# First-layer biases as pairs of 32-row matmuls behind the second token tile

**Profile.** How to read it: one execution, slowest core, us unless ns; L and a number is a source line. 1 busy time by engine, 2 the same in 40 slices (tenths; PEclk the granted TensorE clock), 3 DMA queues, 4 the chain that set the end, 5 groups by cost and what they waited for, 6 DMA issues and landing times.

```text
span 381.4 us, 9345 instructions
## 1 busy us (share of the span) xinstructions
PE 343.9 (90%) x3784; PEld 275.8 (72%) x3784; DVE 255.2 (67%) x665; ACT 226.1 (59%) x456; POOL 202.3 (53%) x292
## 2 busy tenths in 40 slices
PE   0787989998998999999998999999998999999993
PEld 0576878767776788777876788777876788878772
DVE  4686797665666776765666786665766776566645
ACT  3886556767768413667868423667868423665570
POOL 4212777899879014787789014887789012423220
PEclk9999989999999999999999999999999999999998
DMA  7966021300100403300100403300100400000003
GB/s 235 384 188 153 4 71 44 112 0 22 28 9 18 149 3 114 110 2 8 43 6 20 148 5 112 112 0 8 47 4 21 148 4 4 0 1 2 0 2 110
DMA packets 20073, 23.36 MB, mean 61 GB/s; under 512 B 1853, under 2 KB 18365, under 8 KB 19902
## 3 DMA queue, kind: packets, MB, share of 16 engines
q1 hardware_dynamic: 19296, 22.03, 18.9%
q10 hardware_dynamic: 734, 0.74, 0.7%
HBM read 14.37 MB, written 4.19 MB: 49 GB/s over the span
## 4 chain that ended last, share of the span: by engine, by line
PE 48%; ACT 20%; DVE 19%; POOL 5%; DMA 3%; issue 2%; SPq 0%; POOLq 0%; DVEq 0%; ACTq 0%
PE bank L851 8%; ACT u_hi L438 6%; DVE u_lo L691 6%; PE bank L907 5%; PE bank L888 5%; PE bank L872 4%; PE bank L954 4%; DVE st L634 4%; PE bank L993 4%; ACT k_head L450 3%; PE bank L999 3%; PE bank L962 3%; PE bank L980 3%; ACT u_exact L438 3%; DMA tab<-in_tables 3%; PE bank L917 3%
## 5 line engine op out<-in xcount | busy, mean ns | idle before, releaser
L296 POOL TENSOR_TENSOR ve<-mv,eps 128x2 f32<-128x2 f32 x64 | 17.8, 279 | 114.2 <-DVE mv L640 113.8
L691 DVE TENSOR_TENSOR u_lo<-u_exact,u_hi 128x512 fp32r<-128x512 f32 x48 | 38.8, 822 | 37.2 <-ACT u_exact L438 37.2
L408 ACT ACTIVATE zn<-bank,rs 128x256 f32<-128x256 f32 x96 | 40.5, 478 | 36.7 <-POOL rs L298 36.4
L634 DVE BATCH_NORM_STATS2 st<-bank 128x6 f32<-128x256 f32 x96 | 36.3, 419 | 31.4 <-PE bank L962 31.4
L954 PE MATMUL bank<-w,h 128*128 128x256 f32 x192 | 56.5, 380 | 0.0
L962 PE MATMUL bank<-w,h 128*128 128x256 f32 x192 | 54.5, 379 | 0.0
L663 DVE TENSOR_TENSOR sT<-bank,const 128x512 f32<-128x512 f32 x64 | 43.2, 686 | 11.6 <-PE bank L851 11.3
L417 ACT ACTIVATE u_exact<-bank 128x256 f32<-128x256 f32 x32 | 12.3, 384 | 64.6 <-PE bank L907 64.6
L298 POOL TENSOR_TENSOR rs<-ve,minus_half 128x2 f32<-128x2 f32 x64 | 47.9, 748 | 5.0
L993 PE MATMUL bank<-u_hi,w_hi 128*128 128x512 f32 x96 | 41.6, 433 | 4.0 <-ACT u_hi L438 4.0
L438 ACT ACTIVATE u_hi<-bank,vec 128x512 fp32r<-128x512 f32 x48 | 34.9, 786 | 10.0 <-PE bank L980 9.9
(11 more groups left out here) (87 smaller groups left out, 681.3 us busy)
## 6 DMA issues: line engine op xcount, KB each, us to landing
x<-in_x SPq DMA_DIRECT2D x8, 512.0 KB, 3.5
ctx<-in_ctx SPq DMA_DIRECT2D x8, 512.0 KB, 4.7
q_two<-qT SPq DMA_DIRECT2D x64, 64.0 KB, 2.0
out<-zn SPq DMA_DIRECT2D x8, 512.0 KB, 3.9
tab<-in_tables SPq DMA_DIRECT2D x4, 512.0 KB, 10.8
q_int<-in_qweights SPq DMA_DIRECT2D x1, 1536.0 KB, 15.3
shared<-in_scales SPq DMA_DIRECT2D x2, 768.0 KB
zn<-in_bias ACTq DMA_DIRECT2D x1, 195.0 KB
```

The source lines that it names most:

```text
L408: act.activation(zn[:, s, 2 * d + i, :], bank[2 * s + d][:, i * D:(i + 1) * D], ACT.Identity, scale=rs[:, s, d, i:i + 1]).then_inc(zn_read ...
L634: dve.bn_stats(st[:, s, d, i, :], src(s, d, i)).then_inc(ln_st, 1)
L691: dve.tensor_tensor(u_lo[:, f], u_exact[:, f], u_hi[:, f].bitcast(F32), ALU.subtract).then_inc(u_lo_ready[f], 1)
```

**Timings so far.**

| what | value |
|---|---|
| time, median (range) | 383.16 us (382.07 to 385.76) |
| profiled execution: its own time / its span | 383.24 us / 381.4 us |
| mean granted TensorE clock | 0.986 |
| busy: TensorE (PE) / its weight loads (PEld) | 343.9 us (90%) / 275.8 us (72%) |
| busy: VectorE (DVE) / ScalarE (ACT) / GpSimd (POOL) | 255.2 (67%) / 226.1 (59%) / 202.3 us (53%) |
| chain that ended last, by engine | PE 48%, ACT 20%, DVE 19%, POOL 5%, DMA 3% |

**Computes.**

```python
x = x + tanh(g_xattn) * retention(layernorm(x), ctx, ctx)
h = layernorm(x)
for blk in range(3):
    i0, i1 = 2 * blk, 2 * blk + 1
    y = h @ dequant(q[i0], scale[i0]).T + bias[i0] + (h @ la[i0].T) @ lb[i0].T
    y = layernorm(y) * gamma[blk] + beta[blk]
    y = gelu(y)
    y = y @ dequant(q[i1], scale[i1]).T + bias[i1] + (y @ la[i1].T) @ lb[i1].T
    h = y + h
x = x + tanh(g_ffn) * h
```

**Change tried.** The bias matmuls leave `linear1_head`. A new tensor `bias_tiles` holds the three bf16 parts of each bias in rows 0 to 2 and again in rows 32 to 34, other rows zero; it is zeroed by GpSimd and filled by six DMAs that the sync queue issues once all three parts are ready. Behind the second `w1` matmul of token tile 1, `linear1_biases` adds all four tiles' biases in two pairs of matmuls. Each contracts over 32 rows; in a pair one uses rows 0 to 31 and writes into the first bank, the other uses rows 32 to 63 and writes into the second. `start` and `stop` move accordingly, and the first bank's event is now signalled by the last bias matmul for it.

```diff
--- before.py
+++ after.py
@@ -80,6 +80,7 @@
             return w1[:, l // 2] if l % 2 == 0 else w2[:, l // 2]
         ones = sb("ones", [P, P], BF16)
         bias_rows = sb("bias_rows", [P, BLOCKS, D], BF16)
+        bias_tiles = sb("bias_tiles", [2 * PAIR_W, BLOCKS, D], BF16)
 
         x = sb("x", [P, SLOTS, T, D])
         ctx = sb("ctx", [P, SLOTS, T, D])
@@ -147,6 +148,7 @@
         gate_tanh = sem("gate_tanh")
         eps_set, bias_mean, bias_centred = sem("eps_set"), sem("bias_mean"), sem("bias_centred")
         w1_mean, w1_centred = sem("w1_mean"), sem("w1_centred")
+        tiles_zero, bias_moved = sem("tiles_zero"), sem("bias_moved")
         bias_rounded, bias_rest, bias_set = sem("bias_rounded"), sem("bias_rest"), sem("bias_set")
         w_deq, w1_scaled, w2_scaled = sem("w_deq"), sem("w1_scaled"), sem("w2_scaled")
         lora_ps, lora_ev, w1_ready, w2_ready = sem("lora_ps"), sem("lora_ev"), sem("w1_ready"), sem("w2_ready")
@@ -242,6 +244,12 @@
                              ).then_inc(scale_in[k], 16)
             spread_half(0, 0, 1)
             spread_queries(0, 1)
+            sp.wait_ge(tiles_zero, 1)
+            sp.wait_ge(bias_set, 4)
+            for g in range(2):
+                for j in range(3):
+                    sp.dma_start(bias_tiles[PAIR_W * g + j:PAIR_W * g + j + 1],
+                                 bias_rows[PAIR_W * j:PAIR_W * j + 1]).then_inc(bias_moved, 16)
             for p in range(PAIRS - 1):
                 pair(p, True)
             pair(PAIRS - 1, False)
@@ -366,6 +374,7 @@
 
             pool.memset(minus_half[:, :], -0.5).then_inc(half_set, 1)
             pool.memset(ones[:, :], 1.0).then_inc(ones_set, 1)
+            pool.memset(bias_tiles[:, :, :].rearrange("p b d -> p (b d)"), 0.0).then_inc(tiles_zero, 1)
             pool.memset(eps[:, :], LN_EPS).then_inc(eps_set, 1)
             pool.memset(q_two[:, :, :, :, :].rearrange("p s f j n -> p (s f j n)"), 0.0).then_inc(two_zero, 1)
             pool.wait_ge(half_set, 1)
@@ -933,6 +942,22 @@
                         last = pe.transpose(bank[6 + f][:, t * P:(t + 1) * P], zn[:, 1, t, f * P:(f + 1) * P], ident)
                 last.then_inc(h_ps, 1)
 
+            def y1_slice(s, t):
+                return bank[2 * s + t // 2][:, (t % 2) * D:(t % 2 + 1) * D]
+
+            def linear1_biases(p, blk, s):
+
+                if p == 0 and blk == 0 and s == 0:
+                    pe.wait_ge(bias_moved, 16 * 6)
+                    pe.wait_ge(ones_set, 1)
+                for t in range(2):
+                    for g in range(2):
+                        rows = slice(PAIR_W * g, PAIR_W * (g + 1))
+                        done = pe.matmul(y1_slice(s, t + 2 * g), ones[rows, :], bias_tiles[rows, blk, :],
+                                         start=(t == 0 and g == 1), stop=(g == 0), skip_group_check=True)
+                        if t == 1 and g == 0:
+                            done.then_inc(y1_ps, 1)
+
             def linear1_head(p, blk, s, t):
 
                 n = (BLOCKS * p + blk) * SLOTS + s
@@ -944,24 +969,20 @@
                 elif blk > 0 and t % 2 == 0:
 
                     pe.wait_ge(h_res, NF * (n - SLOTS) + 1 + t // 2)
-                if blk == 0 and s == 0 and t == 0:
-                    pe.wait_ge(bias_set, 4)
-                    pe.wait_ge(ones_set, 1)
                 if p == 0 and s == 0 and t == 0:
                     pe.wait_ge(w1_centred, NF * (blk + 1))
-                out = bank[2 * s + t // 2][:, (t % 2) * D:(t % 2 + 1) * D]
-                pe.matmul(out, ones[:, :], bias_rows[:, blk, :], start=(t % 2 == 0), stop=False, skip_group_check=True)
-                pe.matmul(out, hT[s][:, 0, t * P:(t + 1) * P], w1[:, blk, 0, :], start=False, stop=False,
+                pe.matmul(y1_slice(s, t), hT[s][:, 0, t * P:(t + 1) * P], w1[:, blk, 0, :], start=(t == 0), stop=False,
                           skip_group_check=True)
 
             def linear1_tail(p, blk, s, t):
                 n = (BLOCKS * p + blk) * SLOTS + s
                 if blk > 0 and t == 0:
                     pe.wait_ge(h_res, NF * (n - SLOTS) + 2)
-                out = bank[2 * s + t // 2][:, (t % 2) * D:(t % 2 + 1) * D]
-                last = pe.matmul(out, hT[s][:, 1, t * P:(t + 1) * P], w1[:, blk, 1, :], start=False, stop=True,
+                last = pe.matmul(y1_slice(s, t), hT[s][:, 1, t * P:(t + 1) * P], w1[:, blk, 1, :], start=False, stop=(t >= 2),
                                  skip_group_check=True)
-                if t % 2 == 1:
+                if t == 1:
+                    linear1_biases(p, blk, s)
+                elif t == T - 1:
                     last.then_inc(y1_ps, 1)
 
             def linear1(p, blk, s, tiles=range(T)):
```

**Predicted.** TensorE was taken as busy in nearly all feed-forward stretches, with 48% of the chain of waits. Half its saving, about 1.9 us, and nothing for the queue wait or later loads gave 381.3 us, 8 times in 10 between 378.8 and 384.6.

**After the run.** New time over old: 1.0094, so slower.

| what | before | after |
|---|---|---|
| time, median of 22 runs (range) | 383.83 us (380.78 to 388.39) | 389.63 us (384.38 to 391.41) |
| ratio after / before, 95% interval | | 1.0094 (1.0058 to 1.0130) |
| profiled execution: time / span | 383.24 / 381.4 us | 384.38 / 382.6 us |
| mean granted clock of that execution | 0.986 | 0.994 |
| chain: PE / DMA / SPq | 48% / 3% / 0% | 40% / 7% / 2% |

The ratio leaves disturbed runs out; by it the change costs 3.6 us (2.2 to 5.0) of 383.8. Within the runs of one kernel the granted clock and the time go together (the changed kernel: 384.38 us at 0.994, 391.13 us at 0.965), so two single spans can only be compared where their clocks agree. The two profiled executions don't: before the change, 52 to 60 us fell to a granted clock of 0.70 and 0.87, while the changed kernel had 1.00 there.

The account below looks back on a forecast made before the run.

Parts of the forecast that it names:

- Pairs of 32-row matmuls save 3.7 to 5.1 us of TensorE: Feed-forward bias matmuls, about 10.3 us: 3.7 us saved if pairs overlap like the score matmuls, 5.1 with perfect overlap.
- Tiles 0 and 1 lose 0.21 us of bias and gain 0.27, so the first bank is released no earlier: TensorE work ahead of the first bank's event: 0.21 us of bias leaves, about 0.27 comes, so no earlier release.
- the second bank, forecast 0.15 us sooner: In the feed-forward visits, the second bank was to come about 0.15 us sooner, 24 times.
- Half of the TensorE saving reaches the end: Part of the saving disappears into stretches led by GELU on ScalarE; half was counted, about 1.9 us.
- The loads move back by some 3 us and have time to spare; I count nothing: Sync queue: waiting for the last bias part moves the next pair's loads from 54.10 us by some 3 us; cost nothing.
- The way in which it could end slower: 32-row matmuls one after another, weight loads exposed, 0.1 us per pair, 48 times: about 387 us; over 1% slower: 0.09.

**Why the prediction was wrong.**

The prediction was 381.3 us, 0.5% faster, and at most 384.6; the change made the kernel 0.94% slower (ratio 1.0058 to 1.0130), 3.6 us. Two things cause it, and stretches at a granted clock of 1.00 give their sizes. First, in a visit (a slot's first layer of one block, six per pair of sequences) the bank that VectorE reads first is released 0.10 to 0.20 us later and the second bank 0.08 to 0.18 us later, in the two visits that were read. Without the DMAs' part, the four pairs of sequences are so 0.51, 0.42, 0.44 and 0.69 us longer, about 2.1 us; the last is read up to TensorE's last group of transposes. Second, six small DMAs stand ahead of the next pair's loads and make TensorE wait 1.97 us instead of 0.15 us, once, of which 1.35 us reach the start of the next pair. Together 3.4 us.

Of the 2.1 us, full-height biases in the new place, each as long as before, already cost 1.4 us (0.35, 0.36, 0.30 and 0.35). With the second bank's two biases moved behind its own tiles about 0.7 of these 1.4 us came back, so the late first event is shown as the cause of that half. The other half fits the fp32 weight loads behind the transposes that no bias covers any longer, about 0.10 us each, which no run isolates. The form of the matmuls adds the remaining 0.7 us of the 2.1, half of it in the last pair.

- **"Pairs of 32-row matmuls save 3.7 to 5.1 us of TensorE": the step that failed first.** They save nothing. The overlap itself was underrated: two start within 0.01 us of each other and two pairs take about 0.22 us. But each group of four is enclosed by full-height fp32 work, and about 0.10 us is lost at each change between the two tilings, and 0.10 more as the next fp32 weight load stands in the open. A visit's biases take 0.52 us against 0.44. The Trainium skill, "TensorEngine Tiling (Array Packing)", section "Tiling Modes", states the drain at a change of mode; the gaps in this trace agree. The cost was visible in the profile of before and was misread. The 16 records of the score matmuls on 64-row tiles took 1.09 us where perfect pairs take 0.86 (8 times 0.107), and the prediction put the difference down to imperfect overlap, per matmul. In the timeline their pairs follow each other every 0.11 us, and 0.10 us is lost once behind the first pair and once ahead of the next tiling. It is a cost per group, and a group of four can't carry it.
- **"Tiles 0 and 1 lose 0.21 us of bias and gain 0.27, so the first bank is released no earlier": the right question, too small an answer.** From the transposes that open a visit (78.78 us) to the start of the last pair of biases (81.81) and 0.11 us of stream are 3.14 us; before, the same event came after 2.94 (79.03 to 81.97). In the next visit it is 2.93 against 2.83. The 0.22 us of biases that left were right; but up to the first event the new group takes 0.33 us (81.59 to 81.92) and not 0.27, as it starts with the 0.10 us gap. In the first of the two visits 0.10 us comes on top, as no bias covers the first fp32 weight load behind the transposes. And the second bank, forecast 0.15 us sooner, came 0.18 and 0.08 us later (5.06 against 4.88 us, and 4.86 against 4.78). That such a delay costs time is shown with full-height biases in the new place: from one pair's first score matmul to the next pair's were 86.06 us; with the second bank's two biases moved behind its own tiles it was 85.78, against 85.70 before. So the order of work ahead of the first event costs some 0.25 us by itself in each of the first three pairs, and nothing in the last. The 32-row pairs weren't run with that order, so in the changed kernel itself the delay by the order and the delay by the gap aren't separated.
- **"Half of the TensorE saving reaches the end" was applied to a saving that wasn't there.** The rule itself wasn't tested. In the other direction only a part reached the end too: with full-height biases in the new place the first event was 0.30 and 0.21 us late in the two visits that were read (3.24 against 2.94 us, and 3.04 against 2.83), and a pair of sequences, with its six visits, grew by 0.36 us.
- **"The loads move back by some 3 us and have time to spare; I count nothing": failed in both its sizes.** The wait for the last bias part was seen, but not that issuing six DMAs takes 4.43 us of the queue. The loads went out 6.2 us later (60.34 instead of 54.10 us). And they had no time to spare: GpSimd works in program order, `k_prod` of the next pair, which reads `ctx`, stood ahead of the layernorm's `rs` of this one, and GpSimd waited 2.13 us for `ctx`. The kernel before with the DMAs alone took 1.0055 times as long (1.0003 to 1.0108) and showed the wait of 2.12 us; with the DMAs issued behind the first slot's loads the changed kernel had 0.27 us and was 1.35 us shorter in that stretch. The rest of the step held: TensorE's first bias, at 64.9 us, found its tiles there.
- **The way in which it could end slower** was named as exposed weight loads "per pair", up to 387 us. The exposure exists, per group of two pairs; one after another they did not run. Slower by over 1% was given less than one chance in ten. The measured 0.94% falls just short of that, inside the 1% given 0.71, but on the side that the forecast didn't expect, and beyond its range of times.

What stays open, besides the half of the place that no run isolates: the drop of the clock behind the wait. In two of the three profiled executions with the wait the granted clock went to 0.59 and 0.50 in the 4 us behind it, in the third it stayed at 1.00. How much of the measured ratio comes by that way wasn't isolated, nor why the load of `ctx` lands sooner in one execution than in another (the wait was 1.97 and 3.57 us in two of the same kernel).

**What to carry to other kernels.**

Where small row tiles overlap well, ask first how often TensorE enters and leaves them: here four 256-column matmuls saved 0.22 us by pairing and paid 0.3 us for the way in and out. Moving work behind a matmul that another engine waits for moves that engine's start as well, so put ahead of an event only what the event needs. A small DMA can cost its queue as much to issue as a large one (here 0.59 us for 1.5 KB, 0.58 or less for most loads of 512 KB), and its place decides; look for what waits behind the consumer of each load that it delays, since the engine that waits for a late load passes the delay on to unrelated work, as GpSimd did here with 2.13 us.

**What the runs showed of the hardware that was not expected.**

- Two 32-row bf16 matmuls of 256 columns into two banks start within 0.01 us, and the next two follow 0.11 us later, the time of one full-height matmul of that size. Leaving the 128-row tiling and coming back cost about 0.3 us per group (0.52 less 0.22).
- Six DMAs inside the core's memory, 1.5 KB each, took 581 to 1276 ns of the sync queue each (median 590); the two 512 KB loads behind them took 0.58 and 0.50 us.
- A TensorE wait of 2.1 to 3.6 us was followed by a granted clock of 0.50 to 0.59 of full speed over 4 us (0.50 is the lower level, 1.2 GHz) in two executions, and a wait of 1.97 us by none in a third.
